# Later matmul of the weights' variance, mean operations behind the first symmetry check, first x behind the second block's rows

## What was changed

SyncE issues the load of the first tile of `x` after the second tile's rows of `adj` instead of ahead of them. VectorE's `weight_deviation` (four operations on single columns) moves from before the first symmetry check to behind it. TensorE's matmul of the weights' variance moves from behind product 11 to behind product 12.

```diff
@@ sync
                             .then_inc((S("first_half"), arrived)[b], 16)
-                    sp.dma_start(x[:, 0, :], a["x"][0:P, :]).then_inc(S("x_in0"), 16)
                 elif n < T:
                     sp.dma_start(stage[slot(n)], a["adj"][n * P:(n + 1) * P, :]).then_inc(arrived, 16)
+                    if n == 1:
+                        sp.dma_start(x[:, 0, :], a["x"][0:P, :]).then_inc(S("x_in0"), 16)
                     sp.dma_start(x[:, n, :], a["x"][n * P:(n + 1) * P, :]).then_inc(S(f"x_in{n % 8}"), 16)
@@ vector
                 if i == HT + 2:
                     v2_low(HT + 1)
-                    weight_deviation()
                 if i == HT + 4:
                     weight_steps()
                 if i in CHECKS_FIRST:
                     symmetric(CHECKS_FIRST[i])
+                if i == HT + 2:
+                    weight_deviation()
                 if i >= HT + 2:
                     v2_low(i)
@@ tensor
-                if i == HT + 3:
+                if i == HT + 4:
                     pe.wait_ge(S("w_part_var"), 1)
                     pe.matmul(psum[:, 3, 1:2], mem.mean_matrix[:], wtmp[3], start=True, stop=True)\
                         .then_inc(S("w_pvar"), 1)
```

## What the kernel has to compute

```python
x = _layernorm(x + _L0_gnn_ref(x, adj, adj))        # (A + A.T)/2, + I, scaled by degrees, times x
x = _layernorm(x + _L1_gnn_ref(x, adj, rel_pair_index, Wq, bq, Wk, bk))
x = _layernorm(x + _L2_gnn_ref(x, adj, adj_scaling_factor, weight, ...))
x = _layernorm(x + _L3_gnn_ref(x, adj, W_q, b_q, W_k, b_k, W_v, b_v))

# in _L2_gnn_ref
mean = jnp.mean(weight)
std = jnp.std(weight, ddof=1)
w_norm = (weight - mean) / std
weight_q = _weight_quant(w_norm, wgt_alpha, wb)      # clip, round to 7 steps
support = jnp.matmul(x / act_delta, weight_q / wgt_delta)
```

## Baseline

| | |
|---|---|
| time, median of 3 runs | 377.12 us (376.75 to 377.47) |
| profiled execution, time | 377.29 us |
| its span on the slowest core (core 0) | 374.2 us |
| spans of the 8 cores | 372.6 to 374.2 us |
| mean granted TensorE clock of the cores | 0.997 to 1.000 |
| busy in the span: PE (TensorE matmul) | 361.7 us, 97% |
| DVE (VectorE) | 275.6 us, 74% |
| ACT (ScalarE) | 169.0 us, 45% |
| POOL (GpSimd) | 74.9 us, 20% |
| PE's share of the chain that ended last | 81% |

### One profiled run, no edit

The page is one execution under the profiler, slowest core; times in us unless marked ns, Lnnn a source line. Parts: engine busy times, 40 slices in busy tenths (PEclk is TensorE's granted clock), DMA queues, the critical chain, the costliest instruction groups (busy, mean ns, idle before and its releaser), DMA issues.

```text
span 374.2 us, 5559 instructions; the slowest of 8 cores (372.6 to 374.2 us)
## 1 busy us (share of the span) xinstructions
PE 361.7 (97%) x2090; PEld 181.2 (48%) x2090; DVE 275.6 (74%) x558; ACT 169.0 (45%) x228; POOL 74.9 (20%) x139
## 2 busy tenths in 40 slices
PE   7799999999899999999999999999999999999994
PEld 5434444444344444444444444554455757555542
DVE  0687766469988848799987777896578867497684
ACT  1675666533242633556654354413444355352440
POOL 6222222310000012021311121101146323101001
PEclk9999999999999999999999999999999999999999
DMA  6999999980035453767435304013647840000001
GB/s 147 335 335 347 338 339 317 321 325 0 2 105 196 155 198 105 200 168 232 139 108 161 99 28 142 30 33 136 197 142 228 307 141 30 1 2 0 2 1 57
DMA packets 16349, 57.54 MB, mean 154 GB/s; under 512 B 2217, under 2 KB 3009, under 8 KB 13250
## 3 DMA queue, kind: packets, MB, share of 16 engines
q1 hardware_dynamic: 12530, 45.12, 38.1%
q0 software_dynamic: 1344, 7.87, 6.3%
q10 hardware_dynamic: 2448, 4.20, 2.9%
HBM read 52.45 MB, written 4.73 MB: 153 GB/s over the span
## 4 chain that ended last, share of the span: by engine, by line
PE 81%; DVE 5%; DMA 5%; ACT 4%; POOL 2%; issue 1%; SPq 0%; ACTq 0%; POOLq 0%; DVEq 0%
PE psum L1449 36%; PE psum L1430 12%; PE psum L1549 11%; DMA arena<-in_adj 5%; PE psum L1396 4%; PE psum L1482 4%; PE psum L1636 3%; PE psum L1674 1%; PE psum L1610 1%; PE psum L1599 1%; PE psum L1688 1%; PE psum L1566 1%; ACT big L564 1%; PE psum L1587 1%; PE psum L1474 1%
## 5 line engine op out<-in xcount | busy, mean ns | idle before, releaser
L1449 PE MATMUL psum<-big 128*128 128x512 f16 x728 | 162.0, 379 | 0.0
L1449 PEld LDWEIGHTS psum<-big 128*128 128x128 f16 x728 | 70.3, 98 | 81.2
L1549 PE MATMUL psum<-big 128*128 128x512 f16 x256 | 58.7, 379 | 0.0
L1430 PE MATMUL psum<-big 128*128 128x512 f16 x196 | 44.7, 379 | 0.6 <-DVE big L791 0.6
L1549 PEld LDWEIGHTS psum<-big 128*128 128x128 f16 x256 | 24.2, 98 | 25.8
L495 POOL TENSOR_SCALAR small<-small 128x1 f32<-128x1 f32 x16 | 10.2, 636 | 116.7 <-DVE small L925 116.7
L612 ACT ACTIVATE arena<-psum,small 128x512 f32<-128x512 f32 x16 | 11.0, 688 | 47.3 <-PE psum L1482 45.8
L1430 PEld LDWEIGHTS psum<-big 128*128 128x128 f16 x196 | 18.5, 98 | 25.4 <-DVE big L791 4.3
L791 DVE SCALAR_TENSOR_TENSOR big<-arena,small,big 128x512 f16<-128x512 f32 x16 | 12.0, 752 | 20.9 <-ACT big L570 20.9
L576 ACT ACTIVATE big<-arena,small 128x512 f16<-128x512 f32 x16 | 11.4, 719 | 35.4 <-DVE arena L811 28.3
L583 ACT ACTIVATE arena<-arena,small 128x2048 f32<-128x2048 f32 (+15 forms) x16 | 19.1, 1192 | 11.2 <-DVE arena L878 11.2
(11 more groups left out here) (268 smaller groups left out, 508.1 us busy)
## 6 DMA issues: line engine op xcount, KB each, us to landing
arena<-in_adj SPq DMA_DIRECT2D x12, 1024.0 KB, 11.7
arena<-in_x SPq DMA_DIRECT2D x16, 256.0 KB, 12.1
big<-in_adj SPq DMA_DIRECT2D x4, 1024.0 KB, 11.7
x_scratch<-arena ACTq DMA_DIRECT2D x16, 256.0 KB, 4.4
arena<-in_adj SPq DMA_DIRECT2D x3, 512.0 KB, 7.9
arena<-row_scratch SPq DMA_DIRECT2D x1, 1024.0 KB, 14.5
arena<-in_adjT SPq DMA_DIRECT2D x1, 1024.0 KB, 13.8
big<-in_L_w SPq DMA_DIRECT2D x1, 1024.0 KB, 15.7
```

What stands on the lines that cost most here:

```text
L1430: last = pe.matmul(psum[:, j, :], B[:, k, j * P:(j + 1) * P], v1[:, k, h, :], start=(k == 0 and h == 0), stop=(k == T - 1 and h == 1), ski ...
L1449: last = pe.matmul(psum[:, bank(s), :], B[:, k, i * P:(i + 1) * P], v[:, k, h, :], start=(k == first and h == 0), stop=(k == T - 1 and h = ...
L1549: last = pe.matmul(psum[:, bank(THIRD + t), :], b_turned(t, k), v3[:, k, h, :], start=(k == 0 and h == 0), stop=(k == T - 1 and h == 1), s ...
```

## A guess before measuring

TensorE, busy for 97% of the span, was taken to set the end. Plus 0.72 us at the start and minus 1.45 us at the variance matmul gave minus 0.73 us, so 376.4 us, range 375.6 to 377.3.

## Measured

The kernel needs nearly the same time, 0.38% less.

The changed kernel took 375.76 us (median of 6 runs, 375.48 to 376.45) against 377.30 us for the kernel before beside it (6 runs): a ratio of 0.9962, 95% interval 0.9949 to 0.9975, so by the ratio 1.43 us or 0.38% faster (the two medians lie 1.54 us apart). The forecast was 0.73 us. Of the runs told further down, one with the variance matmul alone (380.49 us) and two with the mean operations alone (392.87 and 403.60 us) are in no comparison, since the cores of one die show a lower granted clock (0.925 to 0.983) and a longer span in them. The profiled execution's span is 372.6 us on the slowest core, now core 7, against 374.2 us; the other cores end between 371.1 and 372.5 us.

What follows compares the result with a forecast made beforehand.

Steps and rivals of the forecast that it cites:

- The wait's price: TensorE's variance matmul, put behind the next product, no longer waits for VectorE's four small operations: minus 1.45 us.
- The cost at the start: ScalarE's v1 of block 0 waits for the later x and delays the second rows' sum: plus 0.72 us.
- the step that carried the delay on to TensorE whole: The chain sum, GpSimd, v1, TensorE sets TensorE's start until about 24 us, so the plus 0.72 us counts fully.
- The forecast's strongest objection: Start loses 0.75 us; check rows, VectorE and ScalarE swallow the gain behind the first products: then 377.9 us.
- The move on VectorE: The four operations follow the 2.29 us first symmetry check, end near 104.1 us; VectorE's sum unchanged, nothing behind held.

Runs made afterwards that it cites:

- the variance part alone: Variance matmul behind product 12 and VectorE's four mean operations behind the first symmetry check, x loaded as before, against the kernel before: 375.78 us, ratio 0.9957.

## Looking back

### Why the prediction had the right sign and half the size

**The main cause.** The kernel is faster because TensorE's matmul of the weights' variance no longer stands where its operand isn't ready. It had waited 1.45 us behind a short product (6 matmuls after the small matmul of the mean) for four small operations on VectorE; one product later the operand is 3 us old. With the matmul and VectorE's four operations moved and the load of x left in its place the kernel took 375.78 us against 377.32, as fast as with the whole change (375.76 us). VectorE's first operation with the variance began at 114.0 us in the mean of the cores, against 114.2 us before, so nothing behind was held. The stretch of 58 product matmuls around the variance matmul fell from 14.51 to 12.79 us, on every core.

**The wait's price was too small: 1.45 us forecast, 1.72 us measured.** The forecast took the idle time that the profile gives in brackets. That idle time counts from the end of the matmul before, 0.379 us after its start, but in a stream the next one starts 0.216 us after it. From the start of the last matmul ahead of the small pair to the start of the first behind it lay 2.07 us before and 0.356 us after, a difference of 1.71 us: 1.45 us idle, 0.16 us of overlap that the broken stream lost, and 0.10 us that the small pair, its weights loaded behind the wait, took longer. The Trainium skill (TensorE: Matmul & The Clock Gate, Wait — 56ns, not 53.3ns?) gives columns / 2.4 + 2.5 ns from start to start for back-to-back matmuls at the full clock, which is 216 ns for 512 columns; the trace agrees.

**The cost at the start was too large: 0.72 us forecast, about 0.2 us measured.** The forecast had v1 of the first block wait for x, and the sum of the second rows wait for v1; that mechanism was right. The first x, now queued behind the second rows, lands 0.65 us after them in the mean, 0.15 us before the time at which they used to land (13.17 against 13.32 us), and ScalarE, which takes its instructions in order, holds the sum of those rows until v1 has started: 13.82 us in the mean of the two traces with x moved, against 13.37 us in the four without, 0.45 us later. The forecast had 0.72 us here, since it let x land no earlier than the rows had and charged the whole 0.72 us of v1, where the sum starts 0.63 us behind v1's start. What failed besides is the step that carried the delay on to TensorE whole. In the old order ScalarE waited once more, for the third rows, on most cores: from v1 of block 1 to the sum of the third rows took 0.77 to 0.98 us in the mean of the cores, where 0.63 us is the least, and with x moved it took 0.63 to 0.64 us. The third rows land when they did, so the wait for them took back 0.27 of the 0.45 us, and TensorE's third block started 0.18 us later. With the order of x alone the kernel took 377.49 us against 377.32, and the mean span over cores and runs rose by 0.24 us. On every core of the six traces these first loads landed in the order of their issue. The Trainium skill (DMA: Bandwidth & Descriptors, Queues, rings and completion order) says that each DMA engine consumes descriptors in ring order, though completion is not first in, first out per issuing engine; the landings here agree with the first, and none of them came out of order.

**The sum.** The mean span of the cores fell by 1.83 us with the variance part alone and rose by 0.24 us with x alone, which makes minus 1.59 us, and the whole change has minus 1.55 us. So the parts add up, and the move of the load took from the gain instead of adding to it. The two corrections, 0.27 us at the wait and about 0.5 us at the start (half of it in that delay, half in what the third rows gave back), point the same way and make up the 0.70 us by which the forecast of minus 0.73 us fell short of the measured minus 1.43 us. The range of 375.6 to 377.3 us held the time of 375.76 us, but only by 0.16 us at its lower edge.

**The gain was not swallowed behind the first products.** The forecast's strongest objection was that VectorE, ScalarE and the checks' rows release TensorE with almost no slack there. From the 139th product matmul, behind the place of the wait, to the second product of the third layer with its rounded weights the mean was 45.91 us before and 45.99 us after. The slack is now nearly used up all the same: the last pair of `v2` was ready 1.8 us before TensorE came to it in the kernel before and 0.5 us after the change, in the mean of the cores. With the variance matmul moved but VectorE's order kept, TensorE waited 0.20 to 0.41 us for `v2` on five cores, that stretch grew to 46.17 us, and the kernel took 375.93 us. The move on VectorE, which the forecast gave no price, keeps this off by letting the first check, and with it the load of the second, go about 0.7 us earlier; that it shortens the time is likely but not shown, since the runs with and without it overlap.

**What two traces alone would have told wrongly.** On core 0 TensorE's third block began 0.65 us earlier after the change than before, which looks like a gain from the order of x. It goes with that execution's first rows, which landed 1.60 us earlier on this core and land at different times from core to core and run to run: between 8.5 and 10.8 us in the four traces with x in its old place and between 8.7 and 10.0 us in the two with x moved, with the same mean, 9.4 us.

### What to carry to other kernels

On an engine that takes its work in order and is busy 97% of the time, look for small instructions whose operand comes from another engine, and put them behind a long piece of work; then price the wait by the distance between the starts of the neighbours, not by the idle bracket. A delay put into a chain paced by loads costs only what the next load's wait doesn't give back, so follow the chain to the next wait for data before taking the whole delay. Judge a start-up effect by the mean over cores and runs, with each part alone, since one core's first landing moves by more than the effect.

### What was not expected of the hardware

A wait of TensorE can cost more than itself. With VectorE's mean operations moved behind the check but the matmul left in place, the wait was 3.66 us, 2.21 us more than before, and the kernel took 382.05 us, 4.7 us more: the granted clock fell to 1.2 GHz late in the wait or shortly behind it on seven of eight cores, and the stretch around it took 1.6 to 3.0 us more on these than on the core that stayed at 2.4 GHz. After the wait of 1.45 us in the kernel before no core's clock fell there. The Trainium skill (TensorE: Matmul & The Clock Gate, What's actually happening) says that the throttled clock is the default and that activity releases it; the fall behind the longer wait agrees.
